# The first pair of hidden chunks of the first expert: eight plain block products in two halves of the slots

**Profile.** One profiled execution on the slowest core, in us unless ns is written; L12 is line 12 of the kernel. 1 busy time (PEld: TensorE's weight loads), 2 busy tenths in 40 slices (PEclk: granted clock), 3 DMA queues, 4 the chain that ended last, 5 costly groups with the idle time before them and its releaser, 6 DMA issues. The chain is left out here.

```text
span 2982.7 us, 47653 instructions
## 1 busy us (share of the span) xinstructions
PE 2875.5 (96%) x14553; PEld 2418.7 (81%) x14553; DVE 1838.0 (62%) x3546; ACT 1547.7 (52%) x4091; POOL 1330.8 (45%) x1268
## 2 busy tenths in 40 slices
PE   7899999999999999999984999999999999999998
PEld 6788888888888888888873888878788887878886
DVE  5567677776677776776755474655647474554733
ACT  4555555555555555555533555555555555555553
POOL 2333333433334333333325646565564746565552
PEclk9999999999999999999996999999999999999999
DMA  8212021111111121111112333332433333333322
GB/s 282 51 57 57 26 75 61 42 56 51 52 58 42 56 67 41 53 49 50 43 43 66 120 114 106 109 130 77 130 110 120 111 107 120 99 117 96 121 75 71
DMA packets 166138, 246.72 MB, mean 83 GB/s; under 512 B 37241, under 2 KB 82529, under 8 KB 165911
## 3 DMA queue, kind: packets, MB, share of 16 engines
q1 hardware_dynamic: 148631, 197.09, 21.0%
q0 software_dynamic: 17408, 48.48, 5.2%
HBM read 186.69 MB, written 60.75 MB: 83 GB/s over the span
## 5 line engine op out<-in xcount | busy, mean ns | idle before, releaser
L1212 POOL TENSOR_TENSOR probs<-exp_scores,inv_sums 128x512 f32<-128x512 f32 (+1 forms) x512 | 349.2, 704 | 821.0 <-PE psum L665 463.4
L32 PE MATMUL psum<-wh,hT 128*128 128x512 f32 x3072 | 714.9, 390 | 0.0
L32 PEld LDWEIGHTS psum<-wh,hT 128*128 128x128 f32 x3072 | 574.6, 188 | 118.9
L32 PE MATMUL psum<-xb,wa 128*128 128x512 f32 x2688 | 628.7, 391 | 25.9 <-POOL xb L1851 9.9
L32 PEld LDWEIGHTS psum<-xb,wa 128*128 128x128 f32 x2688 | 504.2, 188 | 140.5 <-ACT p_copy L1549 14.4
L859 ACT ACTIVATE exp_scores<-psum,neg_max 128x154 f32<-128x154 f32 x1024 | 384.3, 392 | 77.3 <-DVE neg_max L966 75.0
L32 PE MATMUL psum<-wo,attnT 128*128 128x512 f32 x1536 | 414.3, 405 | 1.4 <-DVE attnT L948 1.4
L32 PE MATMUL psum<-xT,wq 128*128 128x512 f32 x1536 | 382.5, 397 | 7.2 <-PEq L105 5.8
L32 PEld LDWEIGHTS psum<-xT,wq 128*128 128x128 f32 x1536 | 288.0, 189 | 76.1 <-issue 6.0
L32 PEld LDWEIGHTS psum<-wo,attnT 128*128 128x128 f32 x1536 | 270.6, 189 | 47.9 <-DVE attnT L948 1.8
L32 PE MATMUL psum<-probsT,values 128*128 128x512 f32 x1152 | 282.3, 399 | 0.3
(11 more groups left out here) (186 smaller groups left out, 4079.4 us busy)
## 6 DMA issues: line engine op xcount, KB each, us to landing
w_raw<-in_L_ffn_w_dram SPq DMA_DIRECT2D x256, 256.0 KB, 2.9
x_in<-in_L_ffn_w_dram SPq DMA_DIRECT2D x64, 512.0 KB, 4.7
x_in<-in_x_dram SPq DMA_DIRECT2D x16, 1024.0 KB, 5.3
partial<-in_x_dram SPq DMA_DIRECT2D x64, 256.0 KB, 2.8
x_dram<-x SPq DMA_DIRECT2D x16, 1024.0 KB, 5.1
out_dram<-x SPq DMA_DIRECT2D x16, 1024.0 KB, 7.2
keys_dram<-stage SPq DMA_DIRECT2D x4, 1232.0 KB, 7.2
keys<-keys_dram SPq DMA_DIRECT2D x32, 154.0 KB, 3.1
```

The source lines that it names most:

```text
L32: ins = pe.matmul(out, stationary(s), moving(m), start=first and n == 0, stop=last and n == len(PASSES) - 1, skip_group_check=added)
L1212: ins = pool.tensor_tensor(probs[:, cols].rearrange("p (h n) -> p h n", n=wide)[:, :, 0:n], exp_scores[:, u % 2, :, first:first + n], inv_ ...
```

**Starting point.**

| | before |
|---|---|
| median of 3 runs (lowest to highest) | 2982.47 us (2982.4 to 2982.93) |
| the profiled execution: its time, its span | 2984.4 us, 2982.7 us |
| TensorE matmul busy, share of the span | 2875.5 us, 96% |
| VectorE, ScalarE, GpSimd busy | 1838.0, 1547.7, 1330.8 us |
| TensorE busy in 1570 to 1580, 1580 to 1590, 1590 to 1600 us | 0.00, 0.00, 4.38 us |
| TensorE busy in 1600 to 1610, 1610 to 1620, 1620 to 1630 us | 3.24, 6.88, 9.22 us |
| granted TensorE clock (1.00 is full) in 1600 to 1603, 1603 to 1606, 1606 to 1609, 1609 to 1612 us | 0.50, 0.85, 0.72, 0.50 |
| granted TensorE clock in 1612 to 1614, 1614 to 1616, 1616 to 1618, 1618 to 1620 us | 0.50, 0.50, 0.61, 1.00 |

**Task.**

```python
x = x + tanh(g_xattn[0]) * xattn(layernorm(x), ctx_768, Wq, Wk, Wv, Wo, bo)
x = x + tanh(g_ffn[0]) * ffn(layernorm(x), router_w, w1, w2)

def ffn(x, router_w, w1, w2):            # 8192 tokens, 8 experts, D = 512, F = 2048
    expert_idx = argmax(softmax(x_flat @ router_w))   # C = 1024 slots per expert
    expert_in = rows of x_flat put in (expert, slot)
    hidden = gelu(einsum('ecd,edf->ecf', expert_in, w1))
    expert_out = einsum('ecf,efd->ecd', hidden, w2)
    return expert_out[expert_idx, slot] * gate
```

**Change tried.** The first pair of the first expert is computed as eight plain block products over all 1024 slots, four results with two terms each, in two rounds (k = 0 for the slots of tiles 0 and 1, k = 1 for those of tiles 2 and 3), each matmul over 256 columns instead of 512; they use no sums. They go to banks 0 to 3, and gelu reads the banks directly. A high and a low part of the block B12 are written for it, to parts of `hT`. The second pair now waits for the sums, and no more for the gelus of the first. The first expert's normalisation is done by ScalarE with a scale and a shift that GpSimd makes after the root; the root of tile 0 stands ahead of the gathers of tile 3; the loads of w2 and of w1's third pair wait for all gathers. On VectorE the statistics of tile 3 stand behind the sums and low parts of tile 0. The other experts keep their order; the thresholds of their semaphores are moved to fit the counts.

```diff
+    def plain_part(c, k):
+
+        return psum[:, 2 * k + c // 2, 2 * P * (c % 2):2 * P * (c % 2 + 1)]
+
+    PLAIN = (((A11, B11), (A12, B21)), ((A11, None), (A12, B22)),
+             ((PLAIN_A21, B11), (PLAIN_A22, B21)), ((PLAIN_A21, None), (PLAIN_A22, B22)))
...
+        for t in range(TILES):
+            for half in range(2):
+                sp.wait_ge(xg_gathered[t][half], 16)
+        load_w1(0, 2)
         for j in range(4):
             load_w2(0, j)
-        load_w1(0, 2)
         over_experts(sp, expert)
...
+        def plain(k):
+
+            cols = slice(2 * P * k, 2 * P * (k + 1))
+            pe.wait_ge(wa_lo, 1)
+            pe.wait_ge(t_step, 4 * (k + 1))
+            pe.wait_ge(xb_lo, 4 * (k + 1))
+            for c, terms in enumerate(PLAIN):
+                for n, (a, b) in enumerate(terms):
+                    for h in range(HC):
+                        ins = split_matmul(pe, plain_part(c, k), lambda s: wa[:, 0, s, a, h, :],
+                                           lambda s: b12(s, h, cols) if b is None else xb[:, s, b, h, cols],
+                                           n == 0 and h == 0, n == 1 and h == HC - 1)
+                ins.then_inc(plain_ready, 1)
...
-            if p == 0:
+            if p == 0 or (first(e) and p == 1):
                 pe.wait_ge(xb_lo, 2 * TILES * (e + 1))
                 pe.wait_ge(xb_sums_lo, TILES * (e + 1))
-            after(pe, gelu_done, 4 * n)
+            if not (first(e) and p == 1):
+                after(pe, gelu_done, 4 * n)
...
-        up(0, 0)
+        for k in range(2):
+            plain(k)
...
+            if first(e):
+                act.activation(b12(HI, slice(0, HC), slice(P * t, P * (t + 1))),
+                               psum[:, upper, 0:HC * P].rearrange("p (c n) -> p c n", c=HC), ACT.Copy)
...
+        def w1_hi_plain():
+
+            act.wait_ge(raw1_loaded[0], 16)
+            for a, cols in ((A11, slice(0, P)), (PLAIN_A21, slice(P, 2 * P))):
+                act.activation(wa[:, 0, HI, a:a + 2, :, :].rearrange("p b c n -> p (b c) n"), raw1[:, 0, :, cols],
+                               ACT.Copy).then_inc(wa_hi, 1)
+
+        def normalise_first(t):
+
+            act.wait_ge(ln_rstd, t + 1)
+            for half in range(2):
+                act.activation(xg[:, t, half, :], xg[:, t, half, :], ACT.Identity, bias=shift2[:, t, half:half + 1],
+                               scale=rstd2[:, t, half:half + 1]).then_inc(ln_normed, 1)
+
+        def plain_results():
+
+            act.wait_ge(xb_sums_lo, 1)
+            for k in range(2):
+                cols = slice(2 * P * k, 2 * P * (k + 1))
+                places = hidden[:, 0, cols], kept[:, 0, cols], hidden[:, 1, cols], kept[:, 1, cols]
+                for c, place in enumerate(places):
+                    act.wait_ge(plain_ready, 4 * k + 2 * (c // 2) + 2)
+                    act.activation(place, plain_part(c, k), ACT.Gelu_apprx_tanh).then_inc(gelu_done if k else plain_gelu, 1)
+            hidden_hi(0, 0)
...
-        w1_hi(0, 0)
+        w1_hi_plain()
         w1_hi(0, 1)
+        for t in range(TILES):
+            normalise_first(t)
+            if t:
+                blocks(0, t - 1)
+            if t == 2:
+                block_sums(0, 0)
+        blocks(0, TILES - 1)
+        for t in range(1, TILES):
+            block_sums(0, t)
+        plain_results()
         w2_hi_part(0, 0)
         w2_hi_part(0, 1)
-        blocks(0, 0)
-        for t in range(1, TILES):
-            blocks(0, t)
-            block_sums(0, t - 1)
-        block_sums(0, TILES - 1)
-        up_results(0, 0)
         over_experts(act, expert)
...
+        def w1_lo_plain():
+
+            for k, (a, cols) in enumerate(((A11, slice(0, P)), (PLAIN_A21, slice(P, 2 * P)))):
+                dve.wait_ge(wa_hi, k + 1)
+                ins = dve.tensor_tensor(wa[:, 0, LO, a:a + 2, :, :].rearrange("p b c n -> p (b c) n"), raw1[:, 0, :, cols],
+                                        wa[:, 0, HI, a:a + 2, :, :].bitcast(F32).rearrange("p b c n -> p (b c) n"), ALU.subtract)
+            ins.then_inc(wa_lo, 1)
...
-        w1_sums(0, 0)
+        w1_lo_plain()
         w1_sums(0, 1)
-        w1_lo(0, 0)
+        w1_lo(0, 1)
+        statistics(0, 0)
+        statistics(0, 1)
+        statistics(0, 2)
+        block_sums(0, 0)
+        blocks(0, 0)
+        statistics(0, 3)
+        blocks(0, 1)
+        block_sums(0, 1)
+        blocks(0, 2)
+        blocks(0, 3)
+        block_sums(0, 2)
+        block_sums(0, 3)
+        w1_sums(0, 2)
+        hidden_lo(0, 0)
         w2_lo_part(0, 0)
         w2_lo_part(0, 1)
-        for t in range(TILES):
-            statistics(0, t)
-            if t:
-                normalise(0, t - 1)
-        normalise(0, TILES - 1)
-        for t in range(TILES):
-            block_sums(0, t)
-            blocks(0, t)
-        w1_sums(0, 2)
-        up_results(0, 0)
-        hidden_lo(0, 0)
         over_experts(dve, expert)
...
+        def root_first(t):
+
+            pool.wait_ge(ln_stats, t + 1)
+            pool.tensor_tensor(rstd2[:, t, :], var_eps2[:, t, :], half_neg[:, 0:2], ALU.pow).then_inc(root_taken, 1)
+            pool.wait_ge(root_taken, t + 1)
+            pool.tensor_tensor(shift2[:, t, :], neg_mean[:, t, :], rstd2[:, t, :], ALU.mult).then_inc(ln_rstd, 1)
...
-        for t in range(TILES):
-            root(0, t)
+        gather_next(0, 0)
+        gather_next(0, 1)
+        gather_next(0, 2)
+        root_first(0)
+        gather_next(0, 3)
+        for t in range(1, TILES):
+            root_first(t)
         for t in range(TILES):
             sums_lo(0, t)
-        pool.wait_ge(wa_lo, 1)
-        w1_lo(0, 1)
+        pool.wait_ge(wa_lo, 2)
         over_experts(pool, expert)
```

More of the change, by code:

```diff
@@ L1257 @@
 B11, B21, B22, T1, T2, T3, T4 = range(7)
+PLAIN_A21, PLAIN_A22 = 2, 3
 def ffn_block(nc, stack, sb, env):
@@ L1293, in ffn_block @@
     rstd2 = sb(stack, "rstd2", [P, TILES, 2], F32)
+    neg_mean = sb(stack, "neg_mean", [P, TILES, 2], F32)
+    shift2 = sb(stack, "shift2", [P, TILES, 2], F32)
     sem = lambda name: stack.enter_context(nc.semaphore(name))
@@ L1311, in ffn_block @@
     y_ready, y_done = sem("y_ready"), sem("y_done")
+    plain_ready, root_taken, plain_gelu = sem("plain_ready"), sem("root_taken"), sem("plain_gelu")
     dve_waits_met, pool_waits_met, sp_waits_met = sem("dve_waits_met2"), sem("pool_waits_met2"), sem("sp_waits_met2")
@@ L1356, in slot_sums, with upper_copy, b12 @@
         return sums[:, :, :, :]
+    def upper_copy(e, t):
+        if first(e):
+            return kept[:, 14 + t // 2, 2 * P * (t % 2):2 * P * (t % 2 + 1)].rearrange("p (c n) -> p c n", c=HC)
+        return x_upper[:, :, :]
+    def b12(s, c, cols):
+        if isinstance(c, slice):
+            return hT[:, 2 + c.start:2 + c.stop, s, cols]
+        return hT[:, 2 + c, s, cols]
+    def plain_part(c, k):
+        return psum[:, 2 * k + c // 2, 2 * P * (c % 2):2 * P * (c % 2 + 1)]
+    PLAIN = (((A11, B11), (A12, B21)), ((A11, None), (A12, B22)),
+             ((PLAIN_A21, B11), (PLAIN_A22, B21)), ((PLAIN_A21, None), (PLAIN_A22, B22)))
     def over_experts(engine, body):
@@ L1443, in up @@
             product(W_BANK, S1, T1, True).then_inc(w_step, 1)
-            pe.wait_ge(copied, 3 * n + 1)
+            pe.wait_ge(copied, 3 * n - 2)
             product(X_BANK, S2, T2, False).then_inc(x_step, 1)
-            pe.wait_ge(copied, 3 * n + 2)
+            pe.wait_ge(copied, 3 * n - 1)
             product(W_BANK, S4, B22, False).then_inc(w_step, 1)
-            pe.wait_ge(copied, 3 * n + 3)
+            pe.wait_ge(copied, 3 * n)
             product(X_BANK, S3, T3, False).then_inc(x_step, 1)
             product(Z_BANK, A12, B21, True).then_inc(z_step, 1)
-            pe.wait_ge(c22_ready, n + 1)
+            pe.wait_ge(c22_ready, n)
             product(X_BANK, A22, T4, False).then_inc(x_step, 1)
@@ L1509, in blocks @@
             act.wait_ge(xT_ready, 2 * b + 2)
-            after(act, t_step, 4 * b - 2)
-            act.activation(x_upper[:, :, :], psum[:, upper, 0:HC * P].rearrange("p (c n) -> p c n", c=HC), ACT.Copy)\
+            if not first(e):
+                after(act, t_step, 4 * b - 2)
+            act.activation(upper_copy(e, t), psum[:, upper, 0:HC * P].rearrange("p (c n) -> p c n", c=HC), ACT.Copy)\
                .then_inc(upper_copied, 1)
+            if first(e):
+                act.activation(b12(HI, slice(0, HC), slice(P * t, P * (t + 1))),
+                               psum[:, upper, 0:HC * P].rearrange("p (c n) -> p c n", c=HC), ACT.Copy)
             act.activation(xb[:, HI, B11:B21 + 1, :, P * t:P * (t + 1)].rearrange("p b c n -> p (b c) n"),
@@ L1529, in w1_hi @@
             act.wait_ge(raw1_loaded[r], 16 * (PAIRS // 2 * e + p // 2 + 1))
-            after(act, x_step, 4 * (n - 1))
+            if first(e) and p == 2:
+                act.wait_ge(plain_ready, 8)
+            else:
+                after(act, x_step, 4 * (n - 2))
```

(61 more changed lines are left out.)

**Predicted.** TensorE was taken to bound the kernel except at the first expert's start; plain products ending 3.8 us before the old second-pair start, less a 2.2 us stall, gain 1.6 us, giving 2980.8 us, range 2977.0 to 2985.0.

**Effect.** About level: a run takes 0.2% less time than it did.

| | before | after |
|---|---|---|
| median of 20 runs each (lowest to highest) | 2982.98 us (2977.24 to 2989.3) | 2977.48 us (2973.01 to 2981.04) |
| ratio of the times, 95% interval | | 0.998 (0.9974 to 0.9987) |
| the profiled execution: its time, its span | 2984.4, 2982.7 us | 2975.7, 2974.0 us |
| TensorE matmul busy | 2875.5 us, 96% | 2872.7 us, 97% |

The kernel is 5.5 us faster by the medians; by the interval of the ratio the gain lies between 3.9 and 7.8 us. 2980.8 was predicted, with a range from 2977.0 to 2985.0. The sign held, the time lies only 0.5 us inside the lower end of the range, and the gain is more than three times the one forecast.

The account below looks back on a forecast made before the run.

Parts of the forecast that it names:

- The waits that go: At the first expert's start, TensorE's 9.88 us wait for the sums and 0.78 us wait for the gelu disappear.
- The last transposition comes later: At the first expert's start, TensorE's last transposition ends at about 1607.8 us, 4.6 us later than before.
- The plain products take 14.2 us: First pair of the first expert: 96 matmuls over 256 columns, 13.2 us at full clock plus about 1 at half clock.
- a line drawn through two other kinds of matmul: Rate for 256-column matmuls, 0.137 us each, from 0.157 us at 308 columns and 0.233 at 512.
- The way to the other side that the prediction named: Plain products: matmuls at 0.157 us add 1.9 us, longer half clock 2 us more; time about 2984.8 us.
- The stall of the second pair behind ScalarE's gelus and copies: In the second pair, TensorE waits 2.2 us for ScalarE's first copy, queued behind gelus, high parts and w2 copies.
- The sum: At the first expert's start: plain products ending 3.8 us earlier, less the 2.2 us stall, gain 1.6 us.
- The gain at the w2 products is carried unchanged to the end of the kernel: After the first expert's start, the 1.6 us gain stays unchanged to the end, since TensorE is busy from there.

**Why the prediction had the direction and mis-sized the gain.**

The main cause of the gain is that the first expert's first products no longer wait for the low parts of the input sums. Before, TensorE stood still for 9.88 us between the last transposition and the first product; with eight plain products, which read no sums, it goes on at once. Putting that one wait back into the changed kernel made it 12.2 us slower by the medians (2989.72 against 2977.48 us) and moved the first product by 10.75 us and the first w2 products by 12.0. The plain products with the gathers, loads, roots and normalisation as before gave 3.9 of the 5.5 us by the medians (2978.79 against 2982.72 us), and in the traces reached the w2 products 4.9 us earlier than before, against 5.5 for the full change. The new order of that work alone, without the plain products, gave no gain: 2984.95 us, 2.2 us slower by the medians, ratio 1.0009, interval 1.0000 to 1.0018.

Point by point, each step of the prediction first, in times from the first gather of the stage (1581.17 us in the trace before, 1579.29 after):

- The waits that go, 9.88 us for the sums and 0.78 us of the second pair for the gelu of the first: right, neither is in the trace after.
- The last transposition comes later: right, by less than forecast. Its end was put at 26.6 us (4.6 us later than before); the last transpositions start at 23.54 and the first product follows at 25.15, 3.1 us behind the end of the transpositions before and 1.45 us earlier than forecast. The reason given, the statistics of tile 3 behind tile 0's sums and low parts, was shown: with them ahead of those, in a kernel otherwise like the changed one, the first product starts at 22.84. Counting this as the price of the new order was wrong in part: with the old order the transpositions end at 21.8, but the first product then waits for VectorE's low parts until 24.81, so the new order loses only 0.34 us there.
- The plain products take 14.2 us, 13.2 at full clock and 1 for the start at half clock: this is the term that was mis-sized most. They took 12.13 us. 18 matmuls over 256 columns go from 1607.21 to 1609.37 us, 0.120 us each, where a line drawn through two other kinds of matmul (308 and 512 columns) had given 0.137; over 96 matmuls that is 1.6 us. One end of that line rested on a slow case. Its six matmuls over 308 columns (0.94 us, 0.157 each) stand right behind the router's small ones; in the same trace six that stand behind matmuls over 512 columns take 0.85 us from start to start, 0.142 each, and 42 over 512 columns in the middle of an expert take 9.52 us, 0.227 each. A line through these two gives 0.120 for 256 columns, which is what was measured. The rows of the kernel before:

```profile
...
712.38 1.01 PE L32 MATMUL psum<-keys,qT 128*128 128x308 f32 x6
713.23 0.60 PE L662 MATMUL psum<-ident,probs 128*128 128x128 f32 x4
...
2474.44 9.68 PE L32 MATMUL psum<-xb,wa 128*128 128x512 f32 x42
2483.96 5.60 PE L32 MATMUL psum<-wh,hT 128*128 128x512 f32 x24
...
```

  The Trainium skill, "TensorE: Matmul & The Clock Gate", section "Back-to-back issue gap", has N/2.4 + 2.5 ns for an isolated gap at full clock, 109 ns for 256 columns: by this estimate 96 of them would be 10.5 us. The trace is 10% above that, and the measured 0.120 us decides.

  The remaining 0.4 us is the clock: the start below full clock cost 0.6 us here instead of the 1 us forecast, the granted clock being 1.00 from 1606 us on. That is luck. In the other four kernels with plain products they took 13.06 to 13.40 us, 1.5 to 1.9 us more than 96 times 0.120. The way to the other side that the prediction named had these matmuls at 0.157 us, against 0.120 in the trace, and 2 us more at half clock, of which these four kernels show 0.5 to 0.9.
- The stall of the second pair behind ScalarE's gelus and copies, 2.2 us: right in kind, 1.60 us in size. From the second pair to the w2 products it went from 9.64 to 11.45 us, 1.81 more. With the high parts of the first two w2 chunks moved ahead of the gelus the wait fell to 0.57 us.
- The sum: 1.6 us forecast, plus 1.45 for the earlier first product, plus 2.1 for the shorter plain products, plus 0.4 for the shorter stall, gives the 5.5 us measured at the w2 products. With plain products of 13.06 to 13.40 us, as in the other four kernels, it would have been 4.3 to 4.6 us (an estimate).
- The gain at the w2 products is carried unchanged to the end of the kernel: in the traces it isn't. The rest of the kernel, from the first w2 products to the end of the span, takes 1347.3 and 1347.4 us in the two kernels whose first pair goes by seven products (the kernel before, and the one with the new order alone), and 1345.7 to 1346.0 us in the five with plain products. So each trace with plain products gains about another 1.3 us behind the stretch of the change, a term that the prediction doesn't have. That the 5.50 us of the medians equal the 5.54 us at the w2 products of one trace may therefore be chance; their interval, 3.9 to 7.8 us, holds the 6.8 us of the ends too.

  The 1.3 us is mostly the pause at the start of the last expert, 1.23 us in the kernel before and 1.43 in the one with the new order alone, for which the profile names nothing that TensorE waited for. The DMA queue q8, which the profile calls an instruction queue, has 2 packets in 2638 to 2642 us of both these traces, just ahead of the pause, and from 2400 us to the end it has 15; in the five other traces it has none before 2800 us and 5 in all. The first line is from 2400 to 2983 us of the kernel before, the second of the changed one:

```profile
q8 instruction: 15, 0.25, 0.2%
...
q8 instruction: 5, 0.08, 0.1%
```

  The other instruction queue, q14, doesn't go with the pause: the kernel with plain products and the order of before has three of its packets in 2638 to 2650 us and no pause. So the pause and the transfers of q8 come and go together in seven traces. That one makes the other isn't shown, and why the plain products should change it is open.

**What to carry to other kernels.**

At the start of a stage, where nothing runs beside it, look at what the first product really reads: a method that saves multiplications but needs sums ahead of it can cost more there (9.88 us of idle TensorE) than it saves (at full clock the seven products take 9.52 us and the eight plain ones, 96 matmuls at 0.120 us, 11.5). Before pricing a step on such a chain, find which of its inputs comes last: a faster or slower chain only counts until the next one ends. Take the rate of a new matmul shape from rows that stand behind matmuls of a like kind, from start to start, and give the clock at its start a range too.

**What the runs showed of the hardware.**

TensorE's clock on resuming differs between executions whose code is the same up to there. In the changed kernel, after the last transpositions, the first 12 plain matmuls took 2.21 us; in the kernel with two high parts of w2 moved ahead of ScalarE's gelus, which come later, they took 2.91. The granted clock in 1603 to 1606 us was 0.56 in the first and 0.50 in the second, and in 1606 to 1609 us 1.00 and 0.65, with TensorE busy throughout in both (the number that counts is again the third from the right; the changed kernel stands first):

```profile
1603.00:1606.00 3.00, 3.00 (x16) 3.00 (x17) 1.35 (x3) 2.24 (x8) 0.53 (x1) 0.56 0.00 0
1606.00:1609.00 3.00, 3.00 (x27) 3.00 (x26) 2.68 (x7) 1.20 (x2) 1.73 (x1) 1.00 0.00 0
...
1603.00:1606.00 3.00, 3.00 (x16) 3.00 (x15) 1.50 (x4) 2.24 (x7) 0.10 (x1) 0.50 0.00 0
1606.00:1609.00 3.00, 3.00 (x19) 3.00 (x18) 2.97 (x9) 1.07 (x2) 2.16 (x1) 0.65 0.00 0
```

The plain products took 12.13 and 13.40 us, so this moves the w2 products by 1.3 us and can hide an edit worth 1 us.

Two VectorE instructions of the changed kernel took six times their usual time beside GpSimd's low parts of the sums:

```profile
...
1610.27 4.96 POOL L1952 TENSOR_TENSOR xb<-kept,xb 128x1024 fp32r<-128x1024 f32 x2 [0.58 <-ACT xb L1568]
1610.46 2.48 DVE L1792 TENSOR_TENSOR block_sums<-x_in 128x256 f32<-128x256 f32 x1
1612.87 2.64 DVE L1793 TENSOR_TENSOR block_sums<-x_in 128x256 f32<-128x256 f32 x1
1615.43 0.41 DVE L1795 TENSOR_TENSOR block_sums<-block_sums,x_in 128x256 f32<-128x256 f32 x1
...
```

GpSimd was busy from 1610.27 to 1615.23 us, and the third of these VectorE instructions, behind that, took 0.41 us. The Trainium skill, "GPSIMD Engine Reference", section "Specifications", says that GpSimd's paths to SBUF are shared with VectorE, with contention where a VectorE instruction has two SBUF inputs; these have two, and the trace agrees. TensorE waited for neither of them.
